# Three of four fp32 products of a graph convolution done as three fp16 products on pairs of halves

**Trace summary.** One profiled execution on the slowest core, in us unless ns is written; L12 is line 12 of the kernel. 1 busy time (PEld: TensorE's weight loads), 2 busy tenths in 40 slices (PEclk: granted clock), 3 DMA queues, 4 the chain that ended last, 5 costly groups with the idle time before them and its releaser, 6 DMA issues.

```text
span 818.0 us, 14774 instructions
## 1 busy us (share of the span) xinstructions
PE 776.2 (95%) x4999; PEld 511.7 (63%) x4999; DVE 655.5 (80%) x1632; ACT 663.1 (81%) x1352; POOL 135.6 (17%) x126
## 2 busy tenths in 40 slices
...
GB/s 242 117 118 74 1 0 0 77 27 26 27 2 1 2 103 1 2 11 94 1 1 17 87 2 1 28 78 1 1 26 78 1 1 26 26 2 1 1 2 103
DMA packets 16047, 28.83 MB, mean 35 GB/s; under 512 B 2288, under 2 KB 3440, under 8 KB 15728
## 3 DMA queue, kind: packets, MB, share of 16 engines
...
## 4 chain that ended last, share of the span: by engine, by line
PE 51%; DVE 24%; ACT 17%; issue 4%; POOL 2%; SPq 1%; DMA 1%; POOLq 0%; DVEq 0%; ACTq 0%
PE ps L514 50%; ACT gbuf_x L773 4%; ACT gbuf_y L773 3%; DVE z L1025 3%; ACT z L813 2%; DVE lst_y L955 2%; DVE cell_x L993 2%; DVE z L1057 2%; PE ps L666 2%; DVE gbuf_x L1016 2%; POOL lmv_y L1090 1%; ACT z L773 1%; DVE cell_x L1009 1%; ACT gbuf_x L786 1%; ACT z L799 1%
## 5 line engine op out<-in xcount | busy, mean ns | idle before, releaser
L514 PE MATMUL ps<-z,W 128*128 128x256 f16 (+2 forms) x1872 | 322.3, 323 | 12.7 <-DVE z L1025 11.0
L514 PEld LDWEIGHTS ps<-z,W 128*128 128x128 f16 x1872 | 174.7, 97 | 139.5 <-DVE z L1025 15.5
L773 ACT ACTIVATE gbuf_y<-ps,gbias 128x256 f32<-128x256 f32 (+1 forms) x252 | 117.7, 511 | 17.1 <-PE ps L514 16.9
L773 ACT ACTIVATE gbuf_x<-ps,gbias 128x512 f32<-128x512 f32 (+2 forms) x194 | 118.8, 665 | 8.3 <-PE ps L514 7.9
L514 PE MATMUL ps<-hst_y,W 128*128 128x256 f16 (+1 forms) x840 | 117.0, 286 | 0.5
L773 ACT ACTIVATE z<-ps,gbias 128x256 f32<-128x256 f32 (+2 forms) x178 | 91.3, 576 | 18.7 <-PE ps L514 18.5
L514 PEld LDWEIGHTS ps<-hst_y,W 128*128 128x128 f16 x840 | 80.1, 97 | 25.8 <-DVE hst_y L1025 3.7
L514 PE MATMUL ps<-adj_t,z 128*128 128x128 f32 x512 | 65.9, 276 | 1.4 <-DVE z L984 0.7
L514 PEld LDWEIGHTS ps<-adj_t,z 128*128 128x128 f32 x512 | 61.7, 191 | 5.4 <-ACT gbuf_x L773 1.6
L514 PE MATMUL ps<-hst_x,W 128*128 128x512 f16 (+2 forms) x312 | 60.4, 343 | 0.0
L514 PE MATMUL ps<-z,hst_x 128*128 (+1 forms) x128 | 55.2, 593 | 1.7 <-ACT z L758 1.7
(11 more groups left out here) (148 smaller groups left out, 1336.2 us busy)
## 6 DMA issues: line engine op xcount, KB each, us to landing
...
```

The lines of the kernel that those rows point to most:

```text
L514: return pe.matmul(o, w, m, start=start, stop=stop, skip_group_check=True)
L773: a(gate_buf(u, q), gate_bank(g, u, q), ACT.Tanh if q == "g" else ACT.Sigmoid, bias=gbias[:, at:at + 1], scale=scale).then_inc(g_a[t], 1)
```

**Starting point.**

| | before |
|---|---|
| median of 3 runs | 820.07 us (819.66 to 820.73) |
| profiled execution, its own time | 819.79 us |
| its span | 818.0 us |
| PE busy | 776.2 us (95%) |
| PEld busy | 511.7 us (63%) |
| DVE busy | 655.5 us (80%) |
| ACT busy | 663.1 us (81%) |
| POOL busy | 135.6 us (17%) |
| chain that ended last | PE 51%, DVE 24%, ACT 17%, issue 4%, POOL 2% |

**Computes.**

```python
h = relu(einsum('ts,bsh->bth', adj, x @ Wg0 + bg0))
h = relu(einsum('ts,bsh->bth', adj, h @ Wg1 + bg1))
for p in range(1, MAX_SKIP + 1):
    nw = Tv // p
    wins = h[:, :nw * p, :].reshape(Bv * nw, p, Hd)
    last = _lstm_last(Wih[p - 1], Whh[p - 1], bih[p - 1], bhh[p - 1], wins)
    idx = jnp.arange(nw) * p + (p - 1)
    h = h.at[:, idx, :].set(last.reshape(Bv, nw, Hd))
...
x = _layernorm(x + _L0_gnn_ref(x, adj, ...), axis=-1)
x = _layernorm(x + _L1_gnn_ref(x, adj, ...), axis=-1)
```

**Patch.** The node product `agg1` stays fp32. `lin1`, `lin2` and `agg2` become three fp16 matmuls each on high and low halves (high by high, high by low, low by high), with the same number of columns; `adj` and the two weights are split into halves once at the start. An operand chunk in `opB` or `opA` is now a pair of fp16 halves in the bytes that one fp32 chunk had. The high half is written by the eviction that was there before, and a new VectorE step (`Lagg1`, `Llin1`, `Llin2`) reads the PSUM bank again and writes the low half; the next product waits for that step. Orders and AWAY are new for all engines: of the evictions, `lin1.0` goes to VectorE and `lin1.3` to ScalarE, `lin2.2` to VectorE; several `hi`, `lo`, `fc` and `c1` steps of the LSTMs change engines. Of the strings, those of TensorE and VectorE for the loop's turn are shown.

```diff
--- before.py
+++ after.py
...
 PE_LOOP = """
-    agg1.0 agg1.1 agg1.2 input.310 agg1.3 lin1.0 lin1.1 lin1.2 lin1.3 input.311 norm1.0 input.320 norm1.1
-    hidden.320 input.321 hidden.321 input.330 hidden.330 lin2.0 norm1.2 input.331 lin2.1 hidden.331 agg2.0 lin2.2
-    norm1.3 input.410 agg2.1 lin2.3 input.411 input.420 agg2.2 hidden.420 agg2.3 input.421 hidden.421 input.110
-    input.430 hidden.430 input.111 input.431 hidden.431 input.112 input.113 input.440 hidden.440 input.210
-    input.441 hidden.441 input.211 input.220 hidden.220 norm2.0 norm2.1 input.221 norm2.2 hidden.221 norm2.3"""
+    agg1.0 agg1.1 agg1.2 input.310 agg1.3 input.311 input.320 lin1.0 lin1.1 lin1.2 hidden.320 norm1.0 input.321
+    hidden.321 norm1.1 input.330 lin2.0 hidden.330 lin1.3 input.331 lin2.1 norm1.2 hidden.331 norm1.3 agg2.0 lin2.2
+    input.410 agg2.1 lin2.3 input.411 agg2.2 input.420 hidden.420 agg2.3 input.421 hidden.421 input.110 input.430
+    hidden.430 input.111 input.431 hidden.431 input.112 input.113 input.440 hidden.440 input.210 input.441
+    hidden.441 input.211 input.220 hidden.220 norm2.0 norm2.1 input.221 norm2.2 hidden.221 norm2.3"""
...
 DVE_LOOP = """
-    c1.311 h.310 h.311 lo.310 fc.320 lo.311 ig.320 cell.320 h.320 hi.320 lin1.3 ig.321 sum1.0 cell.321 sum1.1 h.321
-    stats1.0 fc.330 hi.321 ig.330 cell.330 stats1.1 h.330 hi.330 sum1.2 lo.330 fc.331 stats1.2 ig.331 cell.331
-    h.331 sum1.3 c1.410 hi.331 moments1.0.a lo.331 stats1.3 h.410 hi.410 c1.411 lo.410 h.411 moments1.0.b hi.411
-    moments1.0.c agg2.0 agg2.1 moments1.0.e ig.420 agg2.2 cell.420 agg2.3 fc.421 h.420 ig.421 moments1.1.a hi.420
-    c1.110 lo.420 cell.421 apply1.0 h.110 h.421 ig.430 cell.430 c1.111 h.430 moments1.1.b lo.110 h.111 hi.111
-    moments1.1.c ig.431 hi.430 fc.431 lo.430 c1.112 cell.431 c1.113 lo.111 h.431 h.112 h.113 lo.431 lo.112
-    moments1.1.e lo.113 c1.210 ig.440 fc.440 fc.441 h.210 cell.440 hi.210 ig.441 c1.211 cell.441 lo.210 h.440 h.211
-    hi.211 lo.440 fc.220 h.441 lo.211 ig.220 sum2.0 stats2.0 sum2.1 cell.220 stats2.1 moments2.0.a h.220
-    moments2.0.b hi.220 moments2.0.c sum2.2 moments2.0.e sum2.3 stats2.2 fc.221 ig.221 cell.221 stats2.3 h.221
-    moments2.1.a hi.221 moments2.1.b lo.221 moments2.1.c moments2.1.e apply2.2 apply2.3"""
+    Lagg1.0 Lagg1.1 Lagg1.2 h.310 lo.310 lin1.0 h.311 Llin1.0 lo.311 ig.320 fc.320 Llin1.1 cell.320 sum1.0 Lagg1.3
+    h.320 hi.320 ig.321 stats1.0 cell.321 sum1.1 stats1.1 h.321 ig.330 hi.321 fc.330 Llin1.2 cell.330 moments1.0.a
+    lo.321 moments1.0.b h.330 Llin1.3 Llin2.0 sum1.2 moments1.0.c fc.331 ig.331 cell.331 Llin2.1 h.331 sum1.3
+    lin2.2 Llin2.2 moments1.0.e c1.410 apply1.0 h.410 hi.410 c1.411 lo.410 Llin2.3 h.411 hi.411 agg2.0 stats1.2
+    agg2.1 ig.420 cell.420 agg2.2 h.420 agg2.3 ig.421 cell.421 hi.420 lo.420 c1.110 stats1.3 h.110 ig.430 cell.430
+    h.421 hi.421 moments1.1.a lo.421 c1.111 lo.110 h.430 moments1.1.b ig.431 fc.431 h.111 hi.430 cell.431 c1.112
+    hi.111 lo.430 h.431 c1.113 lo.111 h.112 hi.431 h.113 moments1.1.c lo.431 fc.440 lo.112 lo.113 ig.440 c1.210
+    cell.440 fc.441 h.210 ig.441 hi.210 c1.211 cell.441 lo.210 h.211 h.440 hi.440 moments1.1.e h.441 lo.211 lo.440
+    fc.220 ig.220 sum2.0 cell.220 sum2.1 stats2.0 stats2.1 h.220 moments2.0.a sum2.2 moments2.0.b moments2.0.c
+    fc.221 stats2.2 ig.221 moments2.0.e cell.221 sum2.3 stats2.3 moments2.1.a moments2.1.b moments2.1.c h.221
+    hi.221 lo.221 moments2.1.e apply2.2 apply2.3"""
...
 AWAY = {
-    "c1": {"p": {"310"}},
-    "fc": {"p": {"321", "330+", "331+", "420", "420+", "430"}},
-    "hi": {"a": {"110", "112", "113", "310", "310+", "311", "320+", "330+", "420+", "421", "421+", "430+", "431", "431+", "440", "441", "441+"}},
-    "lo": {"p": {"220", "310+", "311+", "320", "320+", "321", "411", "421", "421+", "431+", "441", "441+"}},
+    "c1": {"p": {"310", "311"}},
+    "fc": {"p": {"320+", "321", "420", "421", "430", "430+", "440+"}},
+    "hi": {"a": {"110", "112", "113", "211", "220", "310", "311", "330", "331", "420+", "421+", "430+", "440+", "441", "441+"}},
+    "lo": {"p": {"220", "320", "320+", "321+", "330", "331", "410+", "411", "411+", "420+", "421+", "430+", "441", "441+"}},
     "agg1": {"a": {0, 1, 2, 3}},
-    "lin1": {"a": {0, 1, 2}},
-    "lin2": {"a": {0, 1, 2, 3}},
+    "lin1": {"a": {1, 2, 3}},
+    "lin2": {"a": {0, 1, 3}},
     "apply1": {"a": {1, 2, 3}},
     "apply2": {"a": {0, 1}},
 }
@@ -274,9 +276,9 @@
             return late[:, at:at + n] if dt is F32 else late[:, at:at + n].bitcast(dt)
 
         x1 = carve(0, 3 * GC).rearrange("p (t c) -> p t c", t=3)
-        opA = carve(6144, GC)
-        h0 = carve(6144, GC, F16).rearrange("p (j l c) -> p j l c", j=GCH, l=2)
-        opB = carve(8192, GC)
+        opA = carve(6144, GC, F16).rearrange("p (j l c) -> p j l c", j=GCH, l=2)
+        h0 = opA
+        opB = carve(8192, GC, F16).rearrange("p (j l c) -> p j l c", j=GCH, l=2)
         H = carve(10240, 2 * GC, F16).rearrange("p (t l c) -> p t l c", t=2, l=2)
         xin = carve(14336, GCH * CH).rearrange("p (j c) -> p j c", j=GCH)
 
@@ -306,6 +308,8 @@
         gbias = sb("gbias", [P, MAX_SKIP * 4])
         adj_t = sb("adj_t", [P, P])[:]
         wg = sb("wg", [P, 2, P])
+        adjh = sb("adjh", [P, 2, P], F16)
+        wgh = sb("wgh", [P, 2, 2, P], F16)
         idh = sb("idh", [P, P], F16)
         bias1_w = sb("bias1_w", [P, P], F16)
         bias1_x = sb("bias1_x", [P, CB, P], F16)
@@ -350,6 +354,7 @@
         v_s = {e: sem(f"v_{e}") for e in "va"}
         r_s = {e: sem(f"r_{e}") for e in "va"}
         s_s = {e: sem(f"s_{e}") for e in "va"}
+        vl_d, rl_d, sl_d = sem("vl_d"), sem("rl_d"), sem("sl_d")
         h0h_a, h0l_d = sem("h0h_a"), sem("h0l_d")
         fin_t, y2_d, st2_d, mv2_d = (sem(n) for n in ("fin_t", "y2_d", "st2_d", "mv2_d"))
         o_s = {e: sem(f"o_{e}") for e in "va"}
@@ -594,6 +599,15 @@
 
                 for b in range(CB):
                     last = mm(o[:, b * P:(b + 1) * P], stat[:, j * CH + b * P:j * CH + (b + 1) * P], mov, first, True)
+                return last
+
+            def paired_products(o, stat, mov, first):
+
+                for b in range(CB):
+                    at = slice(b * P, (b + 1) * P)
+                    mm(o[:, at], stat[:, 0, at], mov[:, 0, :], first, False)
+                    mm(o[:, at], stat[:, 0, at], mov[:, 1, :], False, False)
+                    last = mm(o[:, at], stat[:, 1, at], mov[:, 0, :], False, True)
                 return last
 
             def input_products(g, u):
@@ -660,7 +674,7 @@
                     if kind == "norm1":
 
                         if g > 0:
-                            pe.wait_ge(*chunk_done("lin1", r_s, g - 1, j))
+                            pe.wait_ge(rl_d, chunk_no(g - 1, j))
                         pe.wait_ge(yT_a, chunk_no(g, j))
                         for b in range(CB):
                             last = pe.transpose(o[:, b * P:(b + 1) * P], yT[:, j % 2, b * P:(b + 1) * P], ident)
@@ -673,20 +687,22 @@
                         node_products(o, x1[:, g % 3, :], adj_t, j, True).then_inc(agg1_t, 1)
                     elif kind == "lin1":
 
-                        pe.wait_ge(*chunk_done("agg1", v_s, g, j))
+                        pe.wait_ge(vl_d, chunk_no(g, j))
                         mm(o, bias1_w[:], bias1_x[:, :, :].rearrange("p b c -> p (b c)"), True, False)
-                        mm(o, wg[:, 0, :], opB[:, cols(j)], False, True).then_inc(lin1_t, 1)
+                        mm(o, wgh[:, 0, 0, :], opB[:, j, 0, :], False, False)
+                        mm(o, wgh[:, 0, 1, :], opB[:, j, 0, :], False, False)
+                        mm(o, wgh[:, 0, 0, :], opB[:, j, 1, :], False, True).then_inc(lin1_t, 1)
                     elif kind == "lin2":
 
-                        pe.wait_ge(*chunk_done("lin1", r_s, g, j))
+                        pe.wait_ge(rl_d, chunk_no(g, j))
                         if gw is not None:
                             pe.wait_ge(y_d, chunk_no(gw, j))
                         mm(o, bias2_w[:], bias2_x[:, :, :].rearrange("p b c -> p (b c)"), True, False)
-                        node_products(o, opA, wg[:, 1, :], j, False).then_inc(lin2_t, 1)
+                        paired_products(o, opA[:, j, :, :], wgh[:, 1, :, :], False).then_inc(lin2_t, 1)
                     elif kind == "agg2":
 
-                        pe.wait_ge(*chunk_done("lin2", s_s, g, j))
-                        node_products(o, opB, adj_t, j, True).then_inc(agg2_t, 1)
+                        pe.wait_ge(sl_d, chunk_no(g, j))
+                        paired_products(o, opB[:, j, :, :], adjh, True).then_inc(agg2_t, 1)
                     elif kind == "norm2":
 
                         o = ps[:, bank0["y"] + j, :]
@@ -712,6 +728,7 @@
 
 
             act.wait_ge(ld_adj, 48)
+            a(adjh[:, 0, :], adj_t, ACT.Copy, scale=WS).then_inc(pre_a, 1)
             act.wait_ge(ld_w1, 16)
             a(w1h[:, 0, :], w1, ACT.Copy, scale=WS).then_inc(pre_a, 1)
```

(101 more changed lines are left out.)

26 lines of the change are left out of this document (22 added, 4 removed).

**Forecast.** The prediction took TensorE to bound the kernel, busy 77.5 us of a turn of about 80; cheaper products could save 23 us, half taken as kept, so 820 - 12 = 808 us, with a range of 798 to 820 us.

**Outcome.** New time over old: 0.9747, so faster.

The changed kernel takes 799.66 us (median of 4, 798.38 to 800.21) beside 820.32 us for the kernel before on the same chip (median of 4): a ratio of 0.9747, 95% interval 0.973 to 0.9764, faster by 20.7 us.

A forecast was written before the change was run, and what follows sets the result against it.

The forecast's parts named there:

- TensorE as the bound: In a loop turn of about 80 us, TensorE is busy 77.5 us, so its savings can shorten the time.
- The price of the fp16 products: On TensorE, lin1 as three fp16 matmuls takes 0.65 us a chunk, lin2 and agg2 0.67 us each.
- that of fp32 node products: On TensorE, an fp32 node product (lin2, agg2) takes 0.93 us a chunk of 8 instructions.
- the ceiling: The most the cheaper TensorE products can bring: 2.9 us a turn, 23 us over 8 groups.
- the 23 us of the sum: TensorE's saving on lin1, lin2 and agg2: 0.73 us a chunk, 2.9 us a turn, over 8 groups.
- VectorE's load: Three new passes a chunk at 0.683 us add 8.2 us a turn; with moved steps VectorE comes to about 72.5 us.
- Only half of the saving kept: TensorE and VectorE, both over 92% busy, wait on each other in fixed order; half of 23 us is kept.
- The way to the other side: VectorE becomes the bound, half its 8.2 us a turn shows as TensorE waiting: about 830 us; chance of slower 0.15.

**Why the prediction was right, and what its sum lacked.**

The prediction was that the kernel becomes faster, 808 us with a range of 798 to 820; it took 799.66 us.

**The main cause.** Three of the four convolution products take 0.65 us a chunk instead of 0.86 to 0.89, about 2.6 us of TensorE's time in a turn of some 80 us, and TensorE stays the bound. With the new orders and the added VectorE passes in place, fp32 products took 819.23 us and fp16 products 799.66 us: 19.6 us. The Trainium skill, in "FP8 and Floating Point Precision" under TensorE Precision Notes, has true fp32 as 4 passes through the array, high and low halves each with each. The trace agrees in time: 0.86 us for an fp32 product of 512 columns is four times the 0.216 us of an fp16 one (three take 0.65 us). The change leaves out the fourth product, low by low.

**TensorE as the bound: right.** The prediction had TensorE as what sets the time, busy 77.5 of 80 us. Its busy time over the whole kernel fell by 22.5 us and the span by 20.5 us. The price of the fp16 products was right; that of fp32 node products was a little high, 0.93 us against 0.89 measured for a single chunk, so the ceiling was nearer 21 us (2.6 x 8) than the 23 us of the sum.

**VectorE's load: right in size, and not a bound.** 8.2 us of passes a turn at 0.683 us each, VectorE at 72.5 us a turn: measured 683 ns and 73.0 us. With each pass replaced by a write of zeros of 0.27 us, VectorE had 30.6 us less to do and the kernel gained 1.7 us. TensorE waits 1.1 us for a pass in four of the loop's six turns.

**Only half of the saving kept: wrong, and this is the step that failed.** The prediction halved 23 us to 12 because two engines over 92% busy would wait for each other. Two numbers replace it. First, a term was missing: the new orders and the new division of steps bring 5.5 us by themselves (813.99 us with fp32 products and no passes, against 819.52 us), since they shorten waits that the kernel before had: a turn took 79.12 us instead of 80.60. Second, the loss to waiting is smaller than half: from 813.99 to 799.66 us the products and passes together bring 14.3 us out of about 21 (15.1 if each is set against the kernel before as measured beside it), so about two thirds is kept and a third is lost. The forecast of 808 us missed the time by 8 us, and 5.5 of them are the term that it lacked. A busy share doesn't tell this; the wait of one step does. In the first turn of the loop nothing is lost (77.09 us with the orders alone, 74.49 us after the change, 2.6 us less); in the third turn, where the times are 79.12 and 78.03 us, 1.5 of 2.6 us is, 1.1 of it in one wait for a pass.

**The way to the other side: right as a mechanism, wrong as to what triggers it.** The prediction had the time at 830 us if half of the passes' 8.2 us a turn showed as waiting. It is mostly the place of VectorE's new work and not its amount. With the new products in the old orders the kernel took 892.73 us, and still 874.96 us with zeros written in 0.27 us in place of each pass. The first pass of a turn stands behind VectorE's last layer norm of the turn before, and lin1 waits 8.2 us for it. In the changed kernel the pass stands behind that layer norm too, but two LSTM input products, 3.3 us, are in the gap; with only those put back behind lin1, and ScalarE's step on one of them with it, the kernel took 820.5 us, and the gain was gone. The passes' positions in the old orders were chosen by hand, so 892.73 us shows what the old orders cost with these places, not that no better place in them exists. How much of the 5.5 us is due to steps that changed engines and how much to the sequence was not tried.

**What a wait costs besides itself.** A longer wait also lowered the clock. With the two input products put back, behind a wait of 5.81 us, three matmuls took 1.49 us instead of 0.81, and a third of that kernel's extra 4.1 us a turn was this. The prediction had no term for it, and in the changed kernel's loop it cost next to nothing: TensorE's granted clock was 1.00 in five of the six turns, and the sixth, at 0.98, took 78.10 us beside 77.94 to 78.03 us.
